# A graph network kernel: input loaded first, layer norm beside the list gathers, edge dots on GpSimd later, degrees finished by halves

**Trace summary.** The page is one execution under the profiler, slowest core; times in us unless marked ns, Lnnn a source line. Parts: engine busy times, 40 slices in busy tenths (PEclk is TensorE's granted clock), DMA queues, the critical chain, the costliest instruction groups (busy, mean ns, idle before and its releaser), DMA issues. The chain is left out here.

```text
span 3705.3 us, 84270 instructions
## 1 busy us (share of the span) xinstructions
PE 2700.0 (73%) x17203; PEld 2274.5 (61%) x17203; DVE 2354.8 (64%) x6492; ACT 1545.7 (42%) x4847; POOL 2384.6 (64%) x2424
## 2 busy tenths in 40 slices
PE   1133488888889999998999999943343437777776
PEld 0122388888868888886887888833333325665665
DVE  2788544544556666665555555536656667888887
ACT  0122244444434333333333333345555535555555
POOL 2000377777757777775777777757777757777776
PEclk9999999999999999999999999955555559999999
DMA  3111133333357777775555555511111111111111
GB/s 115 36 24 24 34 93 92 92 92 95 93 156 202 202 203 202 204 202 166 135 134 137 134 136 134 132 13 17 18 18 18 18 20 14 17 17 17 17 17 16
DMA packets 295554, 325.01 MB, mean 88 GB/s; under 512 B 172943, under 2 KB 199449, under 8 KB 295321
## 3 DMA queue, kind: packets, MB, share of 16 engines
q1 hardware_dynamic: 173058, 188.71, 18.4%
q0 software_dynamic: 77504, 77.21, 12.9%
q10 hardware_dynamic: 44948, 58.63, 4.3%
HBM read 193.78 MB, written 131.30 MB: 88 GB/s over the span
## 5 line engine op out<-in xcount | busy, mean ns | idle before, releaser
L764 POOL DMA_INDIRECT l_rows<-y_narrow,l_idx x960 | 929.3, 968 | 648.5 <-ACT l_idx L775 369.0
L764 POOL DMA_INDIRECT l_rows<-t,l_idx x960 | 948.0, 987 | 428.6 <-issue 342.8
L1180 PE MATMUL l_acc<-l_rowx,l_oh 128*125 128x80 f32 x1920 | 384.4, 356 | 484.9 <-DVE l_s L1134 434.0
L1458 PE MATMUL l_p_sum<-l_oh,l_rows 128*128 128x315 f32 (+4 forms) x3200 | 706.7, 367 | 4.1 <-DMA l_rows<-t,l_idx 3.9
L1180 PEld LDWEIGHTS l_acc<-l_rowx,l_oh 128*125 128x125 f32 x1920 | 340.5, 263 | 529.5 <-issue 528.7
L764 POOL DMA_INDIRECT rl_rows<-h_and_dot,rl_idx x480 | 485.9, 1012 | 171.1 <-issue 144.1
L1493 ACT ACTIVATE l_ownT<-l_p_own 128x625 f32<-128x625 f32 x320 | 221.7, 693 | 829.3 <-DVE l_hiddenT L1410 772.9
L1410 DVE TENSOR_TENSOR l_hiddenT<-l_p_sum,l_ownT 128x310 f32<-128x310 f32 (+1 forms) x640 | 279.8, 479 | 447.2 <-PE l_p_sum L1458 447.2
L1458 PEld LDWEIGHTS l_p_sum<-l_oh,l_rows 128*128 128x128 f32 x3200 | 500.7, 191 | 101.8 <-issue 7.3
L1398 DVE TENSOR_SCALAR l_oh<-nodes,l_scalars 128x360 f32<-128x360 f32 (+2 forms) x960 | 427.9, 499 | 12.4 <-ACT l_scalars L1487 12.4
L1088 DVE TENSOR_TENSOR l_rowx<-l_rows,l_scalars 128x240 f32<-128x240 f32 x320 | 130.8, 409 | 473.9 <-DMA l_rows<-y_narrow,l_idx 446.1
(11 more groups left out here) (192 smaller groups left out, 4294.6 us busy)
## 6 DMA issues: line engine op xcount, KB each, us to landing
l_own<-t SPq DMA_DIRECT2D x320, 280.0 KB
t<-l_post SPq DMA_DIRECT2D x160, 280.0 KB
t<-l_post ACTq DMA_DIRECT2D x160, 280.0 KB
l_rows<-y_narrow,l_idx POOLq DMA_INDIRECT x960, 2.4
l_rows<-t,l_idx POOLq DMA_INDIRECT x960
y_narrow<-Y SPq DMA_DIRECT2D x80, 156.2 KB
l_own<-t SPq DMA_DIRECT2D x320, 32.5 KB
rl_rows<-h_and_dot,rl_idx POOLq DMA_INDIRECT x480, 2.5
```

What stands on the lines that cost most here:

```text
L764: pool.indirect_dma_start(out=rows[:, b.slot, g, :], out_offset=None, in_=tab, in_offset=bass.IndirectOffsetOnAxis(ap=idx[:, b.slot, g:g + ...
L1180: mm = pe.matmul(acc[0:BP, t.par, 0:BC], oh[:, t.slot, g, :], rowx[:, t.par, g, :], start=g == 0, stop=g == G - 1)
L1458: mm = pe.matmul(p_sum[:, out_at:out_at + hi - lo], rows[:, b.slot, g, :], oh[:, b.par, oh_at:oh_at + hi - lo], start=k < 2, stop=k > 2)
```

**Starting point.**

| what | us |
|---|---|
| time, median of 3 runs (lowest to highest) | 3707.11 (3706.36 to 3710.03) |
| profiled execution: its time, its span | 3708.02, 3705.3 |
| PE busy over the span | 2700.0 (73%) |
| POOL busy over the span | 2384.6 (64%) |
| DVE busy over the span | 2354.8 (64%) |
| ACT busy over the span | 1545.7 (42%) |
| start of the degree stage; first work of the first layer | 135.50; 416.30 |

**Task.**

```python
deg = segment_sum(concat([w, 2.0 for every node]), dst)
dinv = where(deg > 0, rsqrt(where(deg > 0, deg, 1.0)), 0.0)
norm = dinv[src] * w * dinv[dst]

h = maximum(layernorm(x), 0)
z = h
for i in range(4):                       # w0..w3, b0..b3
    z = segment_sum(norm[:, None] * (z @ w[i])[src], dst) + b[i]
    if i < 3:
        z = relu(z)
x = x + z

h = maximum(layernorm(x), 0)
W_rel = (w_comp @ weight.reshape(16, 30, 16)).reshape(90, 16, 16)
e = concat([h[src] @ Ws.T, edge_attr @ Ws.T, h[dst] @ Ws.T], axis=1) @ Wa.T
msg = einsum('ei,eio->eo', h[src], W_rel[edge_type]) * e
out = x + segment_sum(msg, dst)
```

**Change tried.**

- SyncE issues x first, right after the heads of the target list, in five pieces, each cut by partitions into 112 and 13.
- The layer norm leaves the degree loop. Its centring, squares (ScalarE) and variances are done in setup in ten portions of 16 blocks: one ahead of the begins, four while the lists are gathered, five after. Setup gathers four lists; the edge dots are not among them.
- GpSimd makes the edge dots in the degree stage: eight pieces, each loaded, multiplied and added up as a tree, then a store and a gather, and TensorE turns them behind the degree blocks.
- Copies and scalings of the slot tables go from VectorE to ScalarE, as do the casts that cut the weights into three pieces; the subtractions between them go by quarters.
- VectorE's degree loop holds the one-hot rows alone. Root, reciprocal and the scaled rows follow for 80 blocks at once, after block 80 and after block 160; the rows are stored in eight pieces of 20 blocks.

```diff
...
-                    act.wait_ge(s_beg, 1)
-                    for k in range(2):
-                        act.dma_start(Xb[:, k * XB:(k + 1) * XB, :], blocks(x[k * XB * BN:(k + 1) * XB * BN, :])
-                                      ).then_inc(s_load, 16)
-                    act.wait_ge(s_te, 1)
-                    act.dma_start(te_tab[0:E].rearrange("(p t) -> p t", t=ET), te_e).then_inc(s_tes, 16)
-                    act.wait_ge(s_lanes, 16 * 5 * NQ)
-                    for k in range(2, 4):
-                        act.dma_start(Xb[:, k * XB:(k + 1) * XB, :], blocks(x[k * XB * BN:(k + 1) * XB * BN, :])
-                                      ).then_inc(s_load, 16)
...
+                        for k in range(NB // XC):
+                            for lo, hi in WIDE_ROWS:
+                                sp.dma_start(Xb[lo:hi, k * XC:(k + 1) * XC, :],
+                                             blocks(x[k * XC * BN:(k + 1) * XC * BN, :])[lo:hi, :, :]).then_inc(s_x[k], 16)
...
+                        def squares(k):
+                            act.wait_ge(s_cen, k + 1)
+                            if k >= 2:
+                                act.wait_ge(s_var, k - 1)
+                            act.activation(sq[k % 2], Y3[:, nodes_in(k, CH), :], ACT.Square).then_inc(s_sq, 1)
...
+                        act.wait_ge(s_var, NC)
+                        act.wait_ge(s_slot, 1)
+                        act.copy(scal[:, :, DP:DP + G].rearrange("p b g -> p g b"), dp[:, :, :])
+                        act.mul(scal_rel[:, :, RP:RP + G].rearrange("p b g -> p g b"), dp[:, :, :], -1.0)
+                        act.copy(scal[:, :, D0:D0 + G].rearrange("p b g -> p g b"), d[:, :, :])
+                        act.wait_ge(s_covered, 1)
+                        act.copy(scal[:, :, W0_:W0_ + G].rearrange("p b g -> p g b"), w[:, :, :])
+                        for j in range(COLS):
+                            act.wait_ge(s_mask, j + 1)
+                            act.mul(scal_rel[:, :, RC + j:RC + G * COLS:COLS].rearrange("p b g -> p g b"),
...
+                        for tile, tab in ((lanes_i[0], dst_tab), (lanes_w, w_tab), (lanes_i[1], src_tab),
+                                          (lanes_i[2], type_tab)):
+                            for q in range(NQ):
...
+                        def centred(k):
+                            dve.wait_ge(s_x[k * CH // XC], PARTS)
+                            n = nodes_in(k, CH)
+                            c(dve.tensor_reduce(mean[:, :], X3[:, n, :], AX.X, ALU.add))
+                            c(dve.tensor_scalar(mean[:, :], mean[:, :], 1.0 / C, None, ALU.mult))
+                            dve.tensor_tensor(Y3[:, n, :], X3[:, n, :], spread(mean[:, :], BP, CH * COLS, C),
+                                              ALU.subtract).then_inc(s_cen, 1)
+
+                        def variance(k):
+                            dve.wait_ge(s_sq, k + 1)
+                            dve.tensor_reduce(var[:, nodes_in(k, CH)], sq[k % 2], AX.X, ALU.add).then_inc(s_var, 1)
+
+                        def after_centred(k):
+                            dve.wait_ge(s_cen, k + 1)
+
...
+                        for k in range(1, LN_FIRST):
+                            centred(k)
+                            variance(k - 1)
+                            after_centred(k)
+                        variance(LN_FIRST - 1)
+
+                        dve.wait_ge(s_lanes, 16 * 4 * NQ)
+                        for k in range(3):
+                            dve.tensor_copy(lanes_f[k], lanes_i[k][:, :, :]).then_inc(s_lf, 1)
+                        for k in range(LN_FIRST, NC):
+                            centred(k)
+                            if k > LN_FIRST:
+                                variance(k - 1)
+                            after_centred(k)
+                        variance(NC - 1)
...
+                        dve.wait_ge(s_var, NC)
+                        dve.wait_ge(s_tr, 4)
+                        for j in range(COLS):
+                            dve.tensor_scalar(mask[:, j, :, :], dc[:, :, :], float(j), None, ALU.is_equal
+                                              ).then_inc(s_mask, 1)
+                            dve.wait_ge(s_mask, j + 1)
+                            c(dve.tensor_tensor(scal[:, :, WC + j:WC + G * COLS:COLS].rearrange("p b g -> p g b"),
...
+                        c(dve.tensor_tensor(s[:, :, :], s[:, :, :], valid[:, :, :], ALU.mult))
+                        c(dve.tensor_copy(src_slot[:, :, :].rearrange("p b g -> p g b"), s[:, :, :]))
+
+                    @block.tensor
+                    def _(pe):
+                        pe.wait_ge(s_id, 1)
+                        pe.wait_ge(s_hf, 1)
+                        pe.matmul(p_head[:, 0:ET], ones[0:1, :], head[:, :], start=True, stop=True).then_inc(s_hb, 1)
+                        pe.wait_ge(s_relw, 64)
...
+                deg, pos, rt, rd, dinv, by = [flat[:, k * HN:(k + 1) * HN] for k in range(6)]
...
+                        for h in range(TP):
+                            pool.dma_start(attr[:, :], edge_attr.rearrange("(p t) f -> p (t f)", t=ET)
+                                           [:, h * TE * C:(h + 1) * TE * C]).then_inc(s_attr, 16)
+                            pool.wait_ge(s_attr, 16 * (h + 1))
+                            pool.tensor_tensor(a3, a3, v_rel[0:EP, C:2 * C].rearrange("p (a f) -> p a f", a=1)
+                                               .broadcast_to([EP, TE, C]), ALU.mult).then_inc(s_prod, 1)
+                            pool.wait_ge(s_prod, 4 * h + 1)
+                            for k, n in enumerate((C // 2, C // 4, C // 8)):
+                                pool.tensor_tensor(a3[:, :, 0:n], a3[:, :, 0:n], a3[:, :, n:2 * n], ALU.add
+                                                   ).then_inc(s_prod, 1)
+                                pool.wait_ge(s_prod, 4 * h + 2 + k)
+                            pool.tensor_tensor(te_e[:, h * TE:(h + 1) * TE], a3[:, :, 0], a3[:, :, 1], ALU.add
+                                               ).then_inc(s_dot, 1)
+                            pool.wait_ge(s_dot, h + 1)
+                        pool.dma_start(te_tab[0:E].rearrange("(p t) -> p t", t=ET), te_e[:, :]).then_inc(s_tes, 16)
+                        hold(pool, s_tes, 16)
+                        for q in range(NQ):
...
+                        for k in range(NB // YB):
+                            sp.wait_ge(s_y, k + 1)
+                            for lo, hi in WIDE_ROWS:
+                                sp.dma_start(blocks(yn_tab[k * YB * BN:(k + 1) * YB * BN, :])[lo:hi, :, :],
+                                             Yb[lo:hi, k * YB:(k + 1) * YB, :]).then_inc(s_y0, 16)
...
+                                if k:
+                                    act.wait_ge(s_left, (k - 1) * 4 + q + 1)
+                                act.copy(cut[:, quarter(q), :, k, :], left[:, quarter(q), :, :] if k else
+                                         wcol[:, quarter(q), :, :]).then_inc(s_cut, 1)
+                        act.wait_ge(s_ln, 1)
+                        act.activation(var[:, :], var[:, :], ACT.Sqrt).then_inc(s_std, 1)
+
+                        def stage(b):
+                            if b.from_(4):
...
+                                     acc[0:BP, b.slot, 0:3 * COLS]).then_inc(s_fin, 1)
+
+                        def root_of(h):
+                            act.wait_ge(s_guard, h + 1)
+                            act.activation(rt, deg, ACT.Sqrt).then_inc(s_root, 1)
...
+                        step(Step(0, HALF_NB))
+                        empty(Step(0, HALF_NB - 1))
+                        root_of(0)
+                        stage(Step(0, HALF_NB + 4))
...
+                        dve.tensor_scalar(var[:, :], var[:, :], 1.0 / C, 1e-5, ALU.mult, ALU.add).then_inc(s_ln, 1)
+                        for k in range(2):
+                            for q in range(4):
+                                dve.wait_ge(s_cut, k * 4 + q + 1)
+                                dve.tensor_tensor(left[:, quarter(q), :, :], (left if k else wcol)[:, quarter(q), :, :],
+                                                  cut[:, quarter(q), :, k, :], ALU.subtract).then_inc(s_left, 1)
+                        dve.wait_ge(s_std, 1)
...
+                        def onehot(b):
+                            dve.wait_ge(s_sc, b.n + 1)
+                            if b.from_(4):
+                                dve.wait_ge(s_mm, b.n - 3)
+                            for g in range(G):
+                                ins = dve.tensor_scalar(oh[:, b.slot, g, :], nodes_h[:, :], sc[:, b.slot, g:g + 1], None,
+                                                        ALU.is_equal)
+                            ins.then_inc(s_oh, 1)
+
+                        def finish(h):
+                            c = Chain(dve, s_ln, 2 + 9 * h)
+                            parts = deg_parts[:, half(h), :]
```

(146 more changed lines are left out.)

723 lines of the change are left out of this document (307 added, 416 removed).

**Effect.** The edit saved 3.3% of the run time.

The kernel after takes 3586.51 us, median of 4 runs (3582.13 to 3588.08), against 3707.40 us before: the ratio is 0.9671, 95% interval 0.9654 to 0.9688, a gain of 120.9 us. That is 40 us less than forecast and 4.5 us outside the range. The profiled execution took 3582.13 us with a span of 3580.0 us.

A forecast was written before the change was run, and what follows sets the result against it. Setup was taken as bound by waits, the degree stage by VectorE. Gains of 45 us in setup and 116 in the degree stage sum to 161: 3707 - 161 = 3546 us, range 3508 to 3582 in 8 of 10 cases.

The forecast's parts named there:

- setup: Stage ahead of the degree stage: forecast to end near 90 us where it ended at 135.50, a gain of 45.
- the slot arithmetic: Last chain of setup: 31.5 us before, forecast at 20 with ScalarE's share taken off.
- where the change acts: Everything ahead of the first layer's start at 416.30 us; what follows was to take as long as before.
- the portions of the layer norm: In setup: about 45 us with small steps, half beside the gathers, lasting to 70 us.
- x would be no limit: Setup's load of x, 90 GB/s before: cut into 112 and 13 partitions it should spread over more DMA engines.
- why setup waited: In setup before: VectorE idles 33.11 us for the gathered edge dots and 18.32 us behind the turned lists.
- the end of the degree stage: Last store and bias rows, ahead of the first layer: forecast at about 10 us.
- the pace of the one-hots: Degree loop: 480 one-hots at 167 ns are 80 us, with loop and semaphore overhead 110.
- the two finishes: Degree stage: forecast at 14 us each, their scaled rows 6.8 apiece.
- the cutting of the weights: Start of the degree stage: forecast at about 17 us, against 10.5 before.
- GpSimd's dots fit beside the degree stage: Degree stage: GpSimd's edge dots should fit beside the other work; no time was added for them.
- The rival that did not occur: Degree stage: GpSimd's eight serial pieces at 35 us each, 280 us, giving about 3710 us; no separate chance given.

**Why the prediction was right in direction and 40 us too low.**

**The main cause of the gain.** The time fell by 120.9 us. In the traces it is 125.95 us ahead of the first layer, of which setup gave 48.1 and the degree stage 77.8. The degree stage gained because the layer norm left VectorE's loop: with its work alone left out of the loop of the kernel before, the kernel took 3623.81 us, 83.6 less than before. Setup gained because x left ScalarE's queue and arrives fast, because the begins of the blocks' edges are known sooner, and because the slot arithmetic got shorter. Of these, moving x's transfers alone to SyncE's queue in the kernel before took off 25.6 us (to 3682.17 us), and loading x uncut in the kernel after cost 18.2 us (3604.70 us).

**Right: where the change acts.** The forecast had everything from the first layer on unchanged. The first layer starts 125.95 us sooner and the span is 125.3 us shorter.

**Right in size: setup.** It was forecast to end near 90 us and ends at 87.40, a gain of 48.1 against 45. The begins came at 20.50 us (forecast about 25), the portions of the layer norm ended at about 67 (forecast 70), and the slot arithmetic took 20.2 us (forecast 20). That x would be no limit once it was cut also held: VectorE waited for it once, for 2.17 us.

**Incomplete: why setup waited.** The forecast named two waits of VectorE in setup, 33.11 us for the gathered edge dots and 18.32 us behind the turned lists. With the dots left out of setup of the kernel before, the time fell by only 4.5 us: the wait moved to ScalarE, which stood 32.88 us issuing x. About half of the two waits had x's transfers on ScalarE's queue behind them, which held the store of the dots (issued from 58.57 to 74.99 us, the dots being ready at 51.1) and then ScalarE's own copies: with x on SyncE's queue the two waits shrank to 14.42 and 9.52 us.

A third wait, ahead of both, was not named. In the kernel before, VectorE waits 21.41 us for the bias rows, cuts them, and only then works out the begins, although the runs of targets that these need had been issued by 12.93 us and landed 4.5 to 7.6 us after their issue:

```profile
33.24 0.28 DVE L424 CAST su_b_cuts<-su_b_rows 3x256 bf16<-3x256 f32 x1 [21.41 <-DMA su_b_rows<-in_L_gnn_b]
...
36.76 0.17 DVE L437 CAST su_begin_i<-su_begin 128x2 int32<-128x2 f32 x1
...
58.57 16.42 ACTq L359 DMA_DIRECT2D edge_dot<-Y  x1
```

The change moves the bias rows to the end of the degree stage. By the rows, setup's 48.1 us are 16.4 us less up to the begins (36.93 to 20.50 us), 27.7 less from there until VectorE takes up the lists, 7.3 more from the lists to the slot arithmetic (the five portions of the layer norm), and 11.3 less for that arithmetic (20.2 us for 31.5). No run moved the bias rows alone. How the 27.7 us divide between the queue, the dots and the cut was not measured on one kernel either, and the single effects need not add up.

**Wrong: the pace of the one-hots.** The step that failed is the term that put the 480 one-hots of the degree stage at 80 us of VectorE's instructions, "with loop and semaphore overhead 110". No row stood behind the 30 us of overhead, and the term took VectorE for the engine that sets the pace after the change, as it did before. The 160 blocks took 139.8 us, 29.8 more than forecast. Freed of the layer norm, VectorE was faster than TensorE's loop: four blocks took 3.4 us there, 2.1 of matmuls and the rest gaps of TensorE's own order, with its register waits and its branch. With TensorE's blocks written out with constant waits, and nothing else changed, the kernel took 3543.35 us, 43.2 us less, and the 160 blocks about 99 us, below the forecast 110; in the half without GpSimd's dots beside it a block took 0.50 us.

So most of the missing gain went to a bound that the old loop had hidden. In the degree loop of the kernel before, TensorE idles 166.9 us, 162.9 of them until VectorE's one-hots are there, and that wait covered its own gaps:

```profile
L944 PE MATMUL dg_acc<-dg_cut,dg_oh 128*125 x456 | 80.0, 269 | 166.9 <-DVE dg_oh L930 162.9 <-ACT dg_parts L826 4.0
```

Which part of TensorE's loop costs it, the register waits, the operands addressed by register or the branch, was not separated. The rest of the shortfall in the traces, where the gain is 35 us short of the 161 forecast, is the end of the degree stage (4.8 us), the two finishes (2.1) and the cutting of the weights (1.2), less the 3.1 us that setup gave beyond its forecast. The last 5 us of the 40 are the difference between medians and profiled executions.

**Right, but for the present pace only: GpSimd's dots fit beside the degree stage.** Leaving them out of the kernel after gave 7.6 us by the medians. With TensorE written out, leaving them out gave 23.6 us (3543.35 to 3519.80): the dots do slow VectorE's one-hots, and TensorE's gaps covered most of that.

**Mis-sized a little: the end of the degree stage.** The last store and the bias rows took 14.8 us where 10 were forecast. The bias pieces' transfers start at 282.29 us, behind the issue of the last row stores on the same queue.

**What finishing by halves brought.** With the layer norm merely left out, the old loop's degree stage takes 197.5 us; the new one takes 203.0. The new loop itself is shorter, 139.8 us where the old rounds take 179 (146.7 to 325.6 us). But the two finishes take 30.1 us, which the old order did inside its rounds, the start takes 18.2 us where it took 10.6 (it now makes the layer norm's deviations), and the end, with the bias rows, takes 14.8 where it took 8. So with TensorE's loop setting the pace, the rest of the change in this stage returned nothing over leaving the layer norm out. With TensorE written out, the new degree stage takes about 162 us; the old order with TensorE written out was not run.

**The rival that did not occur.** GpSimd's serial chain could have outlasted the degree stage if each of its eight pieces had taken 35 us. A piece took about 9 us: the loads of two successive pieces start at 98.94 and 107.67 us.

**What to carry to other kernels.**

When the busiest engine of a loop is relieved, find every other engine's own pace per round, gaps between its instructions included, before you divide by the old bottleneck's instruction time. These gaps do not show while the engine waits, so a run that relieves the bottleneck alone may be needed to see them. When a wait ends at a compute engine that also issues transfers, look at that engine's queue of issues first: what it is issuing may be the real wait. And a removed wait has to be followed to the next one on the path, which is best done by removing it alone: here a wait of 33 us was worth 4.5.

**What the runs showed of the hardware that was not expected.**

TensorE's loop with register waits took 3.4 us for four blocks whose matmuls are 2.1 us; written out, 26 matmuls ran in 4.27 us, 164 ns each, without a gap.

An engine that issues x's transfers, in runs of 320 bytes, is held by the issue: ScalarE 32.88 us for two quarters of x, SyncE 67.06 us for four. One cut of 125 partitions into 112 and 13 nearly doubled what x's queue moved: 2.93 MB against 1.51 uncut, both from 20 to 40 us of setup with the same gathers beside it. The Trainium skill, "DMA: Bandwidth & Descriptors", section "Why a DMA increments its semaphore by 16 and not by 1", says that such a transfer runs on the largest number of engines up to 16 that divides its slowest dimension on both sides; by that, as an estimate, 125 partitions use 5 engines and 112 use 16. The traces agree: the packets of that queue took 30.2% of 16 engines' time uncut, which is close to 5 of 16, and 88.0% cut.

GpSimd's arithmetic holds VectorE up. In the kernel after, VectorE's one-hots took 321 ns on average in the half with it and 252 ns in the half without. One of them took 1.67 us and ended with GpSimd's product (at 140.13 and 140.07 us); the timeline:

```profile
138.20 1.87 POOL L638 TENSOR_TENSOR dg_attr<-dg_attr,v_rel 125x800 f32<-125x800 f32 x1 [3.65 <-DMA dg_attr<-in_edge_attr]
138.46 1.67 DVE L745 TENSOR_SCALAR dg_oh<-dg_nodes,dg_scalars 128x125 bf16<-128x125 bf16 x1 [0.49 <-PE dg_acc L800]
```

The Trainium skill, "SBUF — State Buffer", section "SBUF: two separate sides", calls the port pair that GpSimd shares with some of VectorE's instructions (those in a two-port mode or with two inputs from SBUF) an exclusive lock, which whichever starts first holds for its whole instruction while the other blocks. The trace agrees: the product started first, and the one-hot ended 0.06 us after it.
